# Maxima turned one step earlier, and a new order in the queue that issues the transfers

### What is the reference?

```python
def _mha(q, k, v, wq, wk, wv, wo):          # H = 8 heads of 16
    qh = (q @ wq).reshape(B, S, H, dh)      # the same for kh and vh
    scores = jnp.einsum('bqhd,bkhd->bhqk', qh, kh) / jnp.sqrt(dh)
    attn = jax.nn.softmax(scores, axis=-1)
    ctx = jnp.einsum('bhqk,bkhd->bqhd', attn, vh).reshape(B, S, d)
    return ctx @ wo

for c in range(6):                          # one node
    q, k, v = (ew[c, i] * (nodes[src_i] @ We[e_i] + be[e_i]) for i in range(3))
    nodes[c] = act_w[c] * _mha(q, k, v, Wq[c], Wk[c], Wv[c], Wo[c]) + q

x = x + attn_a(layernorm(x))                # 16 heads of 8, queries and keys normalised
x = x + ffn(layernorm(x))
x = x + attn_b(layernorm(x))                # the selective scan
x = x + ffn(layernorm(x))
```

### Which lines change?

The maxima of groups 1, 2, 3 and of the next unit's group 0 are turned at steps 4, 12, 20 and 28 rather than 5, 13, 21 and 29. VectorE takes two of the reciprocals one step later. In SP's order, the loads of "first" come ahead of the previous unit's last context, the maxima of group 1 ahead of its reciprocals, the maxima of group 2 ahead of the context of group 0, the node's store and the mix's inputs, and the next unit's maxima ahead of the reciprocals of group 2.

```diff
-    tasks = {10: ("mix_prev", 0), 5: ("max", 1), 13: ("max", 2), 21: ("max", 3), 29: ("max_next", 0)}
+    tasks = {10: ("mix_prev", 0), 4: ("max", 1), 12: ("max", 2), 20: ("max", 3), 28: ("max_next", 0)}
...
                 if step == 5 and kind != "first":
                     dve_recip(dve, u - 1, 3)
-                elif step in (15, 21, 29):
-                    dve_recip(dve, u, step // 8 - 1)
+                elif step in (16, 22, 29):
+                    dve_recip(dve, u, (step - 16) // 6)
...
         def sp_unit(sp, u, p, kind, nxt2=True):
             n = u + 1
             nxt = kind != "last"
-            if kind != "first":
-                sp_ctx(sp, u - 1, 3)
-                sp_recip(sp, u - 1, 1 - p, 3)
             if nxt and not ffn:
                 sp_load(sp, n, 1 - p, None)
             if kind != "first":
+                sp_ctx(sp, u - 1, 3)
+            sp_max(sp, u, p, 1, rb.count(u, kind, ("max", 1)))
+            if kind != "first":
+                sp_recip(sp, u - 1, 1 - p, 3)
                 sp_spread(sp, u - 1, 1 - p, 3)
-            sp_max(sp, u, p, 1, rb.count(u, kind, ("max", 1)))
             if nxt:
                 sp_stack(sp, n, 1 - p, k_parts, ks, K_PART, s.k_split, s.k_stacked)
                 sp_stack(sp, n, 1 - p, q_parts, qs, Q_PART, s.q_split, s.q_stacked)
+            sp_max(sp, u, p, 2, rb.count(u, kind, ("max", 2)))
             if kind != "first":
                 sp.wait_ge(s.b_taken, rb.count(u, kind, ("mix_prev", 0)))
             sp_ctx(sp, u, 0)
@@
                 if kind != "first":
                     sp_node(sp, u - 1)
                 sp_w2(sp, u)
-            sp_max(sp, u, p, 2, rb.count(u, kind, ("max", 2)))
-            if ffn and nxt2:
-                sp_load(sp, u + 2, p, (s.b_taken, rb.count(u, kind, ("v_next", 0))))
+                if nxt2:
+                    sp_load(sp, u + 2, p, (s.b_taken, rb.count(u, kind, ("v_next", 0))))
             sp_recip(sp, u, p, 0)
...
-            sp_recip(sp, u, p, 2)
             if nxt:
                 sp_max(sp, n, 1 - p, 0, rb.count(u, kind, ("max_next", 0)))
+            sp_recip(sp, u, p, 2)
             sp_spread(sp, u, p, 2)
```

### What does the profiler show before the change?

How to read it: one execution, slowest core, us unless ns; L and a number is a source line. 1 busy time by engine, 2 the same in 40 slices (tenths; PEclk the granted TensorE clock), 3 DMA queues, 4 the chain that set the end, 5 groups by cost and what they waited for, 6 DMA issues and landing times. The chain is left out here.

```text
span 6876.4 us, 130442 instructions
## 1 busy us (share of the span) xinstructions
PE 5912.4 (86%) x40132; PEld 1933.9 (28%) x40132; DVE 5447.8 (79%) x8884; ACT 4381.3 (64%) x5001; POOL 1369.6 (20%) x1612
## 2 busy tenths in 40 slices
PE   4788885999999999999975667499999999999996
PEld 4122221233222323332321222123323332333231
DVE  4777875888887888788857999688888888888885
ACT  2466662777777777777754444177777777777774
POOL 0122111122212211221203444112211221222120
PEclk8799996999999999999987888699999999999998
DMA  3343322444244334434410000244334433443341
GB/s 123 57 66 58 50 40 59 77 83 72 63 83 83 62 71 83 80 59 79 73 32 14 0 0 0 52 79 82 60 76 83 84 58 76 83 79 61 78 73 47
DMA packets 260708, 436.39 MB, mean 63 GB/s; under 512 B 80304, under 2 KB 101936, under 8 KB 259120
## 3 DMA queue, kind: packets, MB, share of 16 engines
q1 hardware_dynamic: 260144, 428.70, 32.8%
HBM read 168.96 MB, written 47.86 MB: 32 GB/s over the span
## 5 line engine op out<-in xcount | busy, mean ns | idle before, releaser
L847 DVE TENSOR_REDUCE ffn_half_max<-banks 128x1 f32<-128x512 f32 x6144 | 3822.4, 684 | 841.4 <-PE banks L600 802.1
L721 ACT ACTIVATE ffn_probs<-banks 128x1024 f32<-128x1024 f32 x3072 | 2988.9, 1021 | 999.6 <-PE banks L617 976.7
L617 PE MATMUL banks<-ffn_q_stack,ffn_k_stack 64*128 64x512 bf16 (+1 forms) x12288 | 2517.4, 387 | 219.4 <-DMA ffn_q_stack<-ffn_max_rows 159.9
L600 PE MATMUL banks<-ffn_k_stack,ffn_q_stack 64*128 64x512 bf16 x6144 | 2218.0, 394 | 73.3 <-DMA ffn_q_stack<-ffn_q_parts 56.4
L627 PE MATMUL banks<-ffn_probs,ffn_v 128*32 128x512 f32 x12288 | 1671.8, 617 | 0.0
L617 PEld LDWEIGHTS banks<-ffn_q_stack,ffn_k_stack 64*128 64x128 bf16 (+1 forms) x12288 | 794.4, 95 | 1712.2 <-ACT ffn_probs L721 1020.2
L600 PEld LDWEIGHTS banks<-ffn_k_stack,ffn_q_stack 64*128 64x128 bf16 x6144 | 583.4, 95 | 895.6 <-DVE ffn_half_max L847 630.7
L847 DVE TENSOR_REDUCE first_half_max<-banks 128x1 f32<-128x512 f32 x1024 | 637.6, 684 | 153.7 <-PE banks L600 150.9
L824 POOL CAST ffn_max_parts<-ffn_negmax 128x16 bf16<-128x16 f32 x192 | 37.9, 198 | 3234.7 <-DVE ffn_negmax L852 2369.7
L721 ACT ACTIVATE first_probs<-banks 128x1024 f32<-128x1024 f32 x512 | 499.1, 1021 | 214.9 <-PE banks L617 212.3
L617 PE MATMUL banks<-first_q_stack,first_k_stack 64*128 64x512 bf16 (+1 forms) x2048 | 423.2, 395 | 72.7 <-DMA first_q_stack<-first_max_rows 61.0
(11 more groups left out here) (223 smaller groups left out, 3817.4 us busy)
## 6 DMA issues: line engine op xcount, KB each, us to landing
ffn_k_stack<-ffn_k_parts SPq DMA_DIRECT2D x576, 128.0 KB
ffn_q_stack<-ffn_q_parts SPq DMA_DIRECT2D x576, 128.0 KB, 9.6
ffn_xk<-node_values SPq DMA_DIRECT2D x48, 512.0 KB, 4.3
ffn_xq<-node_values SPq DMA_DIRECT2D x48, 512.0 KB, 5.3
ffn_xv<-node_values SPq DMA_DIRECT2D x48, 512.0 KB, 6.0
ffn_oT<-ffn_ctx_sb SPq DMA_DIRECT2D x768, 32.0 KB, 2.0
ffn_xr<-node_values SPq DMA_DIRECT2D x48, 512.0 KB, 9.8
ffn_rspread<-reciprocals SPq DMA_DIRECT2D x192, 128.0 KB
```

Of the source, the lines that this page charges most:

```text
L600: nc.tensor.matmul(a_bank(key), qs[pa][rows, 4 * b + pair, qb * P:(qb + 1) * P], ks[pa][rows, 4 * b + pair, half * HALF:(half + 1) * HALF] ...
L617: return nc.tensor.matmul(out[:, b, :], ks[p][rows, at, kb * P:(kb + 1) * P], qs[p][rows, at, (g % 2) * HALF:(g % 2 + 1) * HALF], start=ma ...
L721: nc.scalar.activation(probs[:, at:at + 2, :], b_banks(key), ACT.Exp).then_inc(s.b_taken, 1)
L847: nc.vector.tensor_reduce(half_max[:, g % 2, r % 2, (r % 8) // 2, b, r // 8:r // 8 + 1], a_bank(key), AX.X, ALU.max, negate=True).then_inc ...
```

### How fast was the old version?

| what | value |
|---|---|
| median of 3 runs | 6869.3 us |
| profiled execution, its own time | 6878.19 us |
| its span | 6876.4 us |
| PE busy | 5912.4 us (86%) |
| DVE busy | 5447.8 us (79%) |
| ACT busy | 4381.3 us (64%) |
| POOL busy | 1369.6 us (20%) |
| mean granted PE clock | 0.921 |

### Did it help?

Run time went down by 4.6%.

The kernel after the change takes 6557.18 us (median, 6554.01 to 6559.06), against 6870.18 us for the kernel before on the same chip: a ratio of 0.9542 with a 95% interval of 0.9525 to 0.9558, or 313 us less. The profiled execution's span fell from 6876.4 to 6555.7 us.

What follows compares the result with a forecast made beforehand. PE, DVE and ACT were taken to advance in lockstep, about 2.5 us a step, so any PE wait lengthens the kernel. Gains of 240 us (ffn) and 110 (first), less 40 (reciprocals), gave 310 us: 6560 us, range 6480 to 6700.

Steps and rivals of the forecast that it cites:

- The main cause: ffn, step 16: group 2's maxima transfer queues behind node store, mix inputs and context; issuing it ahead returns 240 us.
- The size of an ffn stall: ffn, group 2: each stall costs about 5 us, more than the 3.3 us idle; 48 x 5 = 240 us back.
- The term that was mis-sized: first: loads moved ahead remove group 1's stall and start the mix on time; with other stalls 14 us a unit, 110 us.
- The cost that was counted too high: DVE: reciprocals no longer sharing a step with turned maxima cost 0.25 us each, three a unit over 56 units, 40 us.
- The rival it named: Context, reciprocals and loads land late for DVE or ACT, so the stall only moves: about 6910 us; slower given 0.04.

### Why was the prediction right, and which terms were off?

**The main cause.** It said that an ffn unit (eight heads of one sequence, 32 steps in four groups) loses time at step 16, the first of group 2, because the small transfer of that group's maxima (the row maxima of its scores, turned into rows), which PE needs there, queues behind larger ones: the store of the node that the unit before has made, the inputs of the mix (which applies the output weights) and the context of group 0. That was right: moving this one issue ahead of them, with every other line as before, took 252.6 of the 313 us (6871.26 to 6618.63 us), though the transfer was issued no sooner and the stacks ahead of it (24 transfers of 128 KB that lay out the next unit's keys and queries) began no sooner. Turning the maxima a step sooner with the old order made the kernel 20 us slower (6891.19 us). What decides is the bytes ahead: with the mix's inputs alone, 641 KB, moved behind, about half of the gain came (6740.14 us).

The trace of the kernel before shows the queue drain in one ffn unit, here 2090 to 2130 us in 40 slices of 1 us (DMA busy tenths, then GB/s), and what ended PE's wait:

```profile
DMA  1699999999999999999999999999855899850001
GB/s 62 197 145 129 127 119 127 123 129 131 129 141 117 131 131 131 131 131 131 131 131 131 131 131 129 141 382 395 330 108 152 287 401 340 324 197 0 0 12 37
...
2120.06 0.37 PE L617 MATMUL banks<-ffn_q_stack,ffn_k_stack 64*128 64x512 bf16 x1 [3.36 <-DMA ffn_q_stack<-ffn_max_rows]
```

The stacks move at about 130 GB/s until about 2115 us. The context, the node's store and the mix's inputs, 1.3 MB issued between 2106 and 2111 us, move only then, to judge by the rates, at 330 to 395 GB/s, and PE starts again behind them. At that rate 1.3 MB are some 3.5 us (an estimate from these slices), close to the 3.36 us of the wait.

The Trainium skill's page "DMA: Bandwidth & Descriptors" (section "Queues, rings and completion order") says that each DMA engine consumes descriptors in the order of its ring; the run with the earlier turn alone agrees, since issuing the maxima 1.5 us sooner behind the same bytes brought nothing.

**The size of an ffn stall.** It counted 5 us a unit, 240 us in all, where the idle was 3.3 us, because the step behind the wait runs on a lowered clock. Measured: 5.35 us a unit, 257 us in 48 units, by the time from ACT's copy of group 2's maxima to its copy of group 3's (26.19 us before, 20.84 us after). The windows of the kernel before around one stall (busy us and instructions of PE, its weight loads, DVE, ACT and POOL; granted clock, DMA share, GB/s):

```profile
2117.00:2120.00 3.00, 0.00 (x0) 0.00 (x0) 0.30 (x2) 0.04 (x1) 0.00 (x0) 1.00 0.80 278
2120.00:2121.20 1.20, 1.14 (x10) 0.77 (x10) 0.61 (x1) 0.10 (x1) 0.00 (x0) 1.00 0.58 167
2121.40:2124.00 2.60, 2.60 (x13) 0.37 (x14) 1.68 (x3) 1.64 (x2) 0.00 (x0) 0.50 1.00 356
2124.60:2126.00 1.40, 1.40 (x14) 0.47 (x14) 1.40 (x3) 0.84 (x1) 0.00 (x0) 0.97 0.68 266
```

The first row is the wait: PE does nothing while the DMA engines are 80% busy. In the third row the granted clock is 0.50, the lower level of 1.2 GHz, with 13 matmuls in 2.6 us; the last row has 14 in 1.4 us. The same steps in the kernel after:

```profile
1997.30:2002.30 5.00, 4.98 (x42) 1.37 (x40) 4.98 (x10) 4.29 (x5) 0.00 (x0) 1.00 0.59 169
```

With no wait the clock stays at 1.00, 2.4 GHz, and PE does 42 matmuls in 5 us. Over the 44 units, the clock was at the lower level for 5.0 us a unit between these two copies before the change, and for none of it after. The Trainium skill's page "TensorE: Matmul & The Clock Gate" (section "HAM oscillation — how this bites in real kernels") tells of a kernel whose waits for transfers send PE back to the lower clock, so that it pays for a wait twice; these windows agree.

**The term that was mis-sized: the first attention.** It counted 14 us for each of the 8 units of the first attention ("first"), 110 us in all, by taking every stall there as gone. First lost 75.9 us. With only the loads of its next unit moved ahead in the order of issues the kernel before became 67.0 us faster (6804.26 us), all of it between ACT's copies of the maxima of groups 1 and 2 (36.03 to 24.23 us a unit), as forecast. The stall at group 2's maxima stayed: from there to group 3's copy first took 26.33 us before and 26.93 us after. The DMA view of the kernel after over one first unit, 622 to 662 us in 40 slices of 1 us (busy tenths, then GB/s):

```profile
DMA  0000030499999999999999999999999950000010
GB/s 6 6 8 0 16 111 20 158 178 121 131 129 121 127 117 129 131 129 131 121 117 125 131 129 119 127 121 139 123 131 131 129 64 6 0 0 0 0 25 8
```

SP's issues in it, and what ended PE's wait:

```profile
627.99 7.69 SPq L971 DMA_DIRECT2D first_k_stack<-first_k_parts  x12
635.72 7.67 SPq L971 DMA_DIRECT2D first_q_stack<-first_q_parts  x12
644.53 1.56 SPq L979 DMA_DIRECT2D first_q_stack<-first_max_rows  x2
...
655.59 0.37 PE L617 MATMUL banks<-first_q_stack,first_k_stack 64*128 64x512 bf16 x1 [3.95 <-DMA first_q_stack<-first_max_rows]
```

The stacks are issued from 628 us on and keep the engines busy at about 130 GB/s until 654 us. The maxima are issued at 644.5 us, as soon as ACT has copied them, and land behind the stacks: ACT should have started step 16 at about 652.5 us (2.5 us after step 15, which started at 650.04 us), but PE's first score for it came at 655.59 us. In ffn the stacks begin 21.4 us ahead of the issue of the maxima, in first only 16.5 us (medians of the kernel after). In first nothing else is left to move behind the maxima: the stacks themselves are in the way. This is read from the trace; no run moved the maxima ahead of the stacks, or the stacks earlier.

**The cost that was counted too high: the reciprocals.** It charged 40 us for the softmax reciprocals on DVE that no longer share a step with a turned maximum, 0.25 us each. They seem to cost 0.09 us each, the growth of the time between two groups' copies that holds one (20.77 to 20.86 and 26.41 to 26.49 us in ffn): three a unit in 56 units are 15 us. The stretch from group 2 to group 3, whose reciprocal had a step of its own before the change too, did not grow: it takes 20.89 us with the order of the maxima alone changed, and 20.84 us in the kernel after. No run moved the reciprocals alone; the earlier turn alone cost 20 us.

That the forecast of 6560 us lies within 3 us of the 6557.18 us is luck: 34 us too much gain in first was about made up by 17 us too little in ffn and 25 us too much cost. With the sizes measured the sum is 257 us in ffn and 76 in first, less 13 us for the reciprocals of ffn, or 320 us; the profiled spans differ by 320.7 us, the medians by 313. Two moves make up the whole: the order of group 2's maxima alone brought 252.6 us and the loads of first alone 67.0, together 319.6 us against 313 measured, so the earlier turn and the other moves bring nothing on balance (no run held just these two).

The rival it named, context, reciprocals and loads landing late instead, did not come about: nothing put late shows up as a new wait of PE, DVE waited 62.8 us for the moved context in ffn, against 65.2 before, and the times between the groups' copies that hold no stall moved by 0.1 us or less.

### What carries over to other kernels?

A small transfer that an engine waits for is worth its place in the queue, not its moment of issue: look at what was issued in the microseconds ahead of it and how long that takes to drain, and put bulk that nobody needs soon behind it. Making the data ready earlier is worthless while the same bytes stand ahead. Price such a stall by the distance between the steps on both sides of it, since the step behind a wait may be slow as well; and before counting every stall of a kind as gone, check what else is still ahead of each one.

### What did the runs show of the hardware?

In the stall shown above the granted clock did not fall in the wait but after it: it read 1.00 through the 3 us of idle and for another 1.2 us of work, and then 0.50 throughout the window of 2.6 us. Of PE's other waits for the maxima in ffn, the first of each phase met a clock that was low already, some saw it fall within their last 1.2 us, and most of the rest up to 1.7 us after their end. In the 160 us of these waits the clock was low for 24 us, and in the 8 us behind each of them for 222 us in all. A trace searched for a low clock only where PE stands idle would miss most of it. The price came to 2 us behind a wait of 3.3 us.

The stacks, transfers of 128 KB from one place of the on-chip memory to another, moved at about 130 GB/s with the DMA engines 90% busy or more, while the transfers behind them, mostly whole 512 KB tiles, ran at 330 to 395 GB/s in the slices from 2116 to 2119 us above. 3 MB of stacks a unit fill the queue for some 24 us (an estimate from that rate), a quarter of a unit, which takes about 93 us in the kernel after.

One unit of first shows a pause in SP's own issues: in the kernel after it issued nothing between 822.7 and 831.2 us, in the middle of twelve like transfers, with no releaser in the profile. It is no effect of the change, for the kernel before and all runs in between pause at the same place of the program, the kernel before from 892.2 to 900.8 us. In both of these stretches the profile lists one packet on each of two DMA queues that it calls "instruction" (q8 and q14). Whether SP waited for its own instructions no run shows, so what held it stays open.
